# When the adjacency groups begin: the opening of a graph and transformer layer

## Chip, cores and metric

The kernel runs on one core of a Trainium2 chip. The metric is the device time of one execution in microseconds; the median of three runs is 1704.11 us (1702.36 to 1705.14).

## What is computed

The input is x, 1250 nodes of 512 features, and 41250 edges as two integer lists, sorted by destination. The reference adds two blocks to x:

```python
x = x + gnn(_layernorm(x), edge_index, W1_l, b1, W1_r, W2_l, b2, W2_r)
x = x + ffn(_layernorm(x)[None], ...)

def sage_conv(x, edge_index, W_l, b_l, W_r):
    src, dst = (edge_index[0], edge_index[1])
    agg = segment_sum(x[src], dst, num_segments=1250)
    cnt = segment_sum(ones, dst, num_segments=1250)
    return (agg / maximum(cnt, 1.0)[:, None]) @ W_l.T + b_l + x @ W_r.T

def gnn(x, ...):
    return sage_conv(relu(sage_conv(x, ..., W1_l, b1, W1_r)), ..., W2_l, b2, W2_r)
```

The feed-forward block (routed spatial and temporal attention, cross attention, an MLP) follows the graph block and is not touched by the change.

## The kernel before, in words

The 1250 nodes are ten tiles (NT) of 125 (P). Matrix products are done three times, on operands cut into a high part (rounded to the engine's fast 32-bit form) and the low remainder: hi x hi, lo x hi, hi x lo (`three`, L763 to L767).

**Adjacency groups.** The neighbour sums are done with a dense matrix AT, F[:, 0:12700], ten blocks of 125 source nodes by 1270 destinations, that holds the count of each edge. It is built in 83 groups (NG) of four columns of edges. For group g ScalarE makes two of the four one-hot tiles of the source (`squares`, L1359, and `one_hots`, L1368), VectorE the other two (L1659) and the four of the destination (L1661); TensorE multiplies them (`group`, L988) into PSUM bank g % 4, and VectorE adds the 125 x 200 result into AT two groups later (`add_group`, L1672). The tiles have four buffers, so that each engine may run up to four groups ahead of TensorE. Beside groups 0 to 39 TensorE does one quarter of a product tile each (`product_part`, x times W1_l from X0), whose rows ScalarE and VectorE take out of PSUM every fourth group (`rows_hi`, L1328, and `rows_lo`, L1579); beside groups 40 to 82 it does the product with W1_r in pieces (VectorE's `plus_bias`, L1719).

**What comes ahead of group 0.** SyncE queues every load in order: the edge lists, x in three copies of two, three and five tiles (`X_LOADS`), five small columns, then the minima and maxima of the edges to DRAM and back, a bias row and the weight units. VectorE turns the edge lists to floats, finds the block of each source node by counting how often it is at least 125 j (L1496 to L1498), and the remainder and key (L1499, L1500). TensorE transposes them (L1149), ScalarE copies them out (L1316). Then the layer norm of the ten tiles: statistics (`stat`, L1510 and L1512), ScalarE's square root (`deviation`, L1235), reciprocal and scaling (L1524, L1525), TensorE's four transposes into banks 6 and 7 (`turn`, L776), ScalarE's copy to ZT (`cols_out`, L1240). VectorE then prepares the offsets of the groups (L1533 to L1548, with the flags of special cases at the end), and X0 is cut from ZT for the whole of x: `cut_hi` on ScalarE (L1248), `cut_lo` on VectorE (L1553). The x tiles lie in F[0:5120], within AT; so POOL zeroes F[5120:12700] at the start (L592) and the first 5120 columns behind the last transpose (L723). Only then do groups start, in VectorE's and ScalarE's order. POOL also cuts each weight unit into hi and lo (`cut_unit`, L597 and L612), the first four ahead of L723; unit 4 waits until the product has used unit 0.

Of the kernel before, what the change touches and what calls it, by code (L numbers as in the profile page):

```python
# [37 lines left out]
LAG = 2  # L38
EPS = 1e-5
# [8 lines left out]
X_LOADS = [(0, 2), (2, 5), (5, NT)]  # L48
HG = NT // 2
NQ = 4  # L50
# [164 lines left out]
def gnn_ffn_program(nc, x, src, dst, weights, qkv_bias, out_bias, row_bias, ln_cols, mlp_b1,  # L215
                    router_w1, router_w2, router_b1, router_b2, out):
    with ExitStack() as ctx:
# [49 lines left out]
        XA = rows(F[:, 0:5120])  # L267
# [168 lines left out]
        def _(eng):  # L436
# [28 lines left out]
            for n, (lo, hi) in enumerate(X_LOADS):  # L465
                eng.dma_start(XA[0:P, lo:hi, :], x[lo:hi, :, :].rearrange("i p f -> p i f")).then_inc(x_in[n], 16)
# [6 lines left out]
            eng.wait_ge(e.mm, 2)  # L473
            eng.dma_start(mm_d.rearrange("m (q j) -> q m j", j=EJ), mm2.rearrange("q (m j) -> q m j", m=2)
                          ).then_inc(e.mmd, 16)
            eng.wait_ge(e.mmd, 16)
            for m in range(2):
                eng.dma_start(dbc[:, m, 0:EC], mm_d[m:m + 1, :].to_broadcast([P, EC])).then_inc(e.mmi, 16)
            load_row(0, ROWB["g2"])
            load_units(0, 16, G0)  # L480
# [7 lines left out]
            for i in range(NT):  # L488
                eng.dma_start(x_again[i], x[i, :, :]).then_inc(xa_in, 16)
# [86 lines left out]
        def _(eng):  # L576
# [15 lines left out]
            eng.memset(F[0:P, 5120:NT * TA], 0.0).then_inc(at_zero, 1)  # L592
# [169 lines left out]
        def _(eng):  # L762
# [102 lines left out]
            def product_part(J, i, k, unit, X, free, n0=0, ready=None, k0=0, since=2):  # L865
# [363 lines left out]
        def _(eng):  # L1229
# [83 lines left out]

            eng.wait_ge(e.tr, 1)
# [98 lines left out]
            cut_hi(sp["s"], lambda k: PB[:, k % 2, :], X0, True)  # L1413
# [69 lines left out]
        def _(eng):  # L1483

            for s, n in ((ln0.tr, 2), (ln0.ev, 2), (ln2.tr, 2), (ln2.ev, 2), (ln3.tr, 2),
# [10 lines left out]
            link(eng.tensor_scalar(h_f, s_f, float(P), None, ALU.is_ge))  # L1496
            for j in range(2, NT):
# [627 lines left out]
```

## Time and profile before

| what | value |
|---|---|
| median of three runs | 1704.11 us |
| the profiled execution, first to last instruction | 1696.5 us |
| first one-hot tile of VectorE | 51.94 us |
| group 12 begins on VectorE | 66.56 us |
| last one-hot tile of VectorE (group 82) | 152.8 us |
| x moves | from 2 to 24 us, 128 GB/s |

The profile is of one execution; its time is given from the first to the last instruction, 7.6 us less than the median of the runs. In rows PE is TensorE, PEld its weight loads, DVE VectorE, ACT ScalarE, POOL GpSimd, SP SyncE. All times of rows are counted from that first instruction. An engine's busy time in a window counts each instruction's own time, so that overlapping ones can reach the window's length.

### The profile page before, as it was taken

How to read it: one execution, taken by the hardware profiler on the slowest of the kernel's cores; microseconds unless marked ns; L12 is line 12 of the kernel's file. 1: busy time of each engine (PE TensorE's matmuls, PEld its weight loads, DVE VectorE, ACT ScalarE, POOL GpSimd, SP SyncE). 2: the span in 40 equal slices, each digit the busy share in tenths (PEclk: the TensorE clock that was granted, in tenths of full speed). 3: DMA queues.
4: the chain of work that ended last, by engine and by line, in shares of the span. 5: the costliest groups of instructions: out<-in, count | busy, mean ns of one | idle time of the engine just before them, and what ended most of it. 6: DMA issues, size and time to landing. Idle time of an engine off the chain costs nothing.

```text
span 1696.5 us, 26357 instructions
## 1 busy us (share of the span) xinstructions
PE 1586.5 (94%) x9714; PEld 1346.9 (79%) x9714; DVE 1136.7 (67%) x1810; ACT 874.2 (52%) x1735; POOL 745.0 (44%) x608
## 2 busy tenths in 40 slices
PE   2788999699999999999999999999999998899997
PEld 1467977588788888888788998878888887678876
DVE  7998735731788988850288885168888887843423
ACT  3796322421588888731178772158878874300100
POOL 3220222144536455233568873353546476632330
PEclk9999999799999999999999999999999999899999
DMA  3000011253021111051223222302211210110111
GB/s 101 19 26 2 26 50 57 76 193 74 1 61 31 32 32 44 20 201 57 61 61 62 58 84 99 85 1 52 41 31 32 61 63 19 38 37 26 49 37 60
DMA packets 37352, 91.62 MB, mean 54 GB/s; under 512 B 6462, under 2 KB 8980, under 8 KB 36717
## 3 DMA queue, kind: packets, MB, share of 16 engines
q1 hardware_dynamic: 37229, 89.99, 19.1%
q8 instruction: 75, 1.23, 0.3%
q14 instruction: 48, 0.39, 0.1%
HBM read 45.40 MB, written 13.86 MB: 35 GB/s over the span
## 4 chain that ended last, share of the span: by engine, by line
PE 80%; DVE 10%; ACT 5%; issue 3%; POOL 1%; DVEq 1%; DMA 0%; SPq 0%; ACTq 0%; POOLq 0%
PE ps L1092 14%; PE ps L1073 13%; PE ps L765 11%; PE ps L766 11%; PE ps L767 11%; PE ps L1058 8%; PE ps L1059 7%; PE ps L1017 1%; PE ps L1018 1%; PE ps L1108 1%; ACT F L1265 1%; ACT F L1359 1%; ACT R L1278 1%; DVE F L1661 1%; PE ps L952 1%
## 5 line engine op out<-in xcount | busy, mean ns | idle before, releaser
L1278 ACT ACTIVATE R<-ps 125x500 fp32r<-125x500 f32 (+3 forms) x632 | 291.7, 508 | 145.1 <-PE ps L1073 143.7
L1860 DVE TENSOR_REDUCE TB<-ps 125x1 f32<-125x1250 f32 (+4 forms) x240 | 299.6, 1263 | 81.8 <-PE ps L1059 56.3
L597 POOL TENSOR_TENSOR w_hi<-w_raw,zero 128x512 fp32r<-128x512 f32 x92 | 107.2, 1166 | 532.7 <-PE ps L767 284.3
L1869 DVE TENSOR_TENSOR R<-ps,R 125x500 fp32r<-125x500 f32 (+3 forms) x632 | 324.2, 570 | 10.8 <-ACT R L1278 10.8
L1265 ACT ACTIVATE F<-ps,TB 125x1250 f32<-125x1250 f32 (+4 forms) x240 | 276.1, 1157 | 90.0 <-DVE TB L1860 90.0
L1092 PE MATMUL ps<-R 125*128 125x252 f32 (+1 forms) x2080 | 288.9, 286 | 2.3 <-DVE F L1912 2.3
L1073 PE MATMUL ps<-ident,F 125*125 125x125 f32 x2040 | 258.8, 274 | 8.3 <-ACT F L1265 7.2
L1092 PEld LDWEIGHTS ps<-R 125*128 125x128 f32 x2080 | 256.0, 189 | 2.6 <-DVE R L1869 1.6
L1073 PEld LDWEIGHTS ps<-ident,F 125*125 125x125 f32 x2040 | 238.5, 189 | 11.7 <-ACT F L1265 11.3
L1058 PE MATMUL ps<-R 128*125 128x512 f32 (+5 forms) x624 | 239.7, 385 | 5.2 <-DVE R L1869 4.0
L597 POOL TENSOR_TENSOR R<-R,zero 128x1250 fp32r<-128x1250 f32 (+1 forms) x48 | 108.9, 2269 | 261.5 <-DMA R<-F 257.2
L765 PE MATMUL ps<-R,w_hi 128*128 128x512 f32 (+3 forms) x576 | 210.4, 365 | 11.3 <-POOL w_lo L612 8.6
L1059 PE MATMUL ps<-R 128*125 128x512 f32 (+5 forms) x624 | 217.4, 351 | 0.0
L766 PE MATMUL ps<-R,w_lo 128*128 128x512 f32 (+3 forms) x576 | 206.0, 358 | 0.0
L767 PE MATMUL ps<-R,w_hi 128*128 128x512 f32 (+3 forms) x576 | 205.8, 357 | 0.0
L765 PE MATMUL ps<-w_hi,R 128*125 128x512 f32 x440 | 178.9, 407 | 5.6 <-DVE F L1995 2.9
L1058 PEld LDWEIGHTS ps<-R 128*125 128x125 f32 x624 | 115.3, 185 | 82.7 <-DVE R L1869 74.6
L766 PE MATMUL ps<-w_hi,R 128*125 128x512 f32 x440 | 174.5, 397 | 0.0
L767 PE MATMUL ps<-w_lo,R 128*125 128x512 f32 x440 | 174.2, 396 | 0.0
L1584 DVE TENSOR_TENSOR F<-ps,brow 125x512 f32<-125x512 f32 x40 | 27.4, 692 | 178.4 <-PE ps L767 178.3
L765 PEld LDWEIGHTS ps<-R,w_hi 128*128 128x128 f32 x576 | 110.4, 192 | 29.2 <-POOL w_lo L612 8.8
L612 POOL TENSOR_TENSOR w_lo<-w_raw,w_hi 128x512 fp32r<-128x512 f32 x92 | 127.8, 1389 | 7.2
(211 smaller groups left out, 2411.2 us busy)
## 6 DMA issues: line engine op xcount, KB each, us to landing
R<-F SPq DMA_DIRECT2D x96, 312.5 KB, 5.2
w_raw<-in_weights SPq DMA_DIRECT2D x88, 256.0 KB, 2.6
F<-in_weights SPq DMA_DIRECT2D x3, 1024.0 KB, 8.1
x_d<-F SPq DMA_DIRECT2D x10, 250.0 KB
zt_d<-F SPq DMA_DIRECT2D x1, 2500.0 KB, 13.6
F<-zt_d SPq DMA_DIRECT2D x1, 2500.0 KB, 9.1
xt_d<-F SPq DMA_DIRECT2D x4, 625.0 KB, 3.0
qc_d<-F SPq DMA_DIRECT2D x4, 625.0 KB, 6.2
```

The costliest lines, as they stand in the source:

```text
L597: return eng.tensor_tensor(to, a, zero[0:to.shape[0], :].to_broadcast(list(to.shape)), ALU.add)
L765: eng.matmul(to, ah, bh, start=first, stop=False)
L766: eng.matmul(to, al, bh, start=False, stop=False)
L767: return eng.matmul(to, ah, bl, start=False, stop=last)
L1058: eng.matmul(piece, QSH[b][:, P * i:P * i + P], keys, start=True, stop=False)
L1059: ins = eng.matmul(piece, QSL[b][:, P * i:P * i + P], keys, start=False, stop=not diagonal)
L1073: ins = eng.transpose(ps[0:P, 3 * (n % 2) + bank, P * (j - j0):P * (j - j0) + P], PW[0:P, n % 2, P * j:P * j + P], ident[0:P, 0:P])
L1092: ins = eng.matmul(ps[:, pair_bank(m), to:to + width], VS[h % 2][:, c, :], probs(K, m, p, offset, width), start=start and p == 0, stop=sto ...
L1265: ins = eng.activation(PW[0:P, n % 2, P * first:P * first + P * blocks], flat(n % 2)[0:P, at:at + P * blocks], ACT.Exp, bias=ngm[0:P, 2 * ...
L1278: eng.activation(probs_run(K, n, 0, part, lo, hi), ps[0:P, 3 * (n % 2) + bank, P * (lo - j0):P * (hi - j0)] .rearrange("p (c t) -> p c t", ...
L1860: ins = eng.tensor_reduce(out=ngm[0:P, 2 * (n % 2) + part:2 * (n % 2) + part + 1], in_=flat(n % 2)[0:P, at:at + P * blocks], op=ALU.max, a ...
L1869: eng.tensor_tensor(probs_run(K, n, 1, part, lo, hi), ps[0:P, 3 * (n % 2) + bank, P * (lo - j0):P * (hi - j0)] .rearrange("p (c t) -> p c ...
```

## The change

- The source's block number is found with two instructions, a scaling and a rounding, in place of nine.
- x is laid out in DRAM with the 125 partitions first. Its tiles are loaded into other places (`XA`: F[15588:], F[20752:] and the bias row's buffer; tile 9 takes tile 0's place later), each copy in two parts, of 120 and 5 partitions (`PARTS`). AT is thus free from the start: ScalarE zeroes F[0:10160] in four pieces ahead of all else, POOL F[10160:12700]; POOL's second memset is gone.
- The transposed tile is cut out of PSUM (banks 4 and 5) at once: `input_hi` on ScalarE, a subtraction on VectorE. ZT, `cut_hi` and `cut_lo` of x are gone.
- Six steps of the norm (`EARLY`) stand ahead of the groups; step i is the statistics of tile i, the norm of tile i - 1 and the low part of tile i - 2. Steps 6 to 11 follow in groups 1, 3, 5, 7, 9 and 11 (`ln_slot`), ScalarE's and TensorE's parts beside them.
- Of the preparation, what only the flags need (`extents`) moves into groups 14 to 19.
- SyncE loads tiles 0 to 8 and units 0 and 1, sends the minima and maxima through DRAM, waits for tile 0's transposes, loads tile 9, units 2 and 3 and the small columns, waits for tile 8's, and goes on with the bias row and unit 4.

```diff
-X_LOADS = [(0, 2), (2, 5), (5, NT)]
+X_LOADS = [(0, 2), (2, 4), (4, 8), (9, 10)]
+EARLY = 6
+def ln_slot(step):
+    return 2 * (step - EARLY) + 1
+PARTS = [(0, 120), (120, P)]
...
-        XA = rows(F[:, 0:5120])
+        XA = ([F[0:P, 15588 + 512 * i:16100 + 512 * i] for i in range(4)]
+              + [F[0:P, 20752 + 512 * i:21264 + 512 * i] for i in range(4)] + [brow[0:P, :], F[0:P, 15588:16100]])
...
+            for n, (at, width) in enumerate(((15588, 2), (16612, 2), (20752, 4))):
+                lo, hi = X_LOADS[n]
+                for p0, p1 in PARTS:
+                    eng.dma_start(F[p0:p1, at:at + 512 * width].rearrange("p (i f) -> p i f", i=width),
+                                  x[p0:p1, lo:hi, :]).then_inc(x_in[n], 16)
+            for p0, p1 in PARTS:
+                eng.dma_start(XA[8][p0:p1, :], x[p0:p1, 8, :]).then_inc(x_in[2], 16)
+            load_units(0, 2, G0)
             eng.wait_ge(e.mm, 2)
...
+            eng.wait_ge(ln0.tr, 1)
+            for p0, p1 in PARTS:
+                eng.dma_start(XA[9][p0:p1, :], x[p0:p1, 9, :]).then_inc(x_in[3], 16)
+            load_units(2, 2, G0 + 2)
+            eng.dma_start(lncol[:], ln_cols[:, 0:6, :]).then_inc(small_in, 16)
...
+            eng.wait_ge(ln0.tr, 9)
             load_row(0, ROWB["g2"])
-            load_units(0, 16, G0)
+            load_units(4, 12, G0 + 4)
...
-                eng.dma_start(x_again[i], x[i, :, :]).then_inc(xa_in, 16)
+                eng.dma_start(x_again[i], x[:, i, :]).then_inc(xa_in, 16)
...
-            eng.memset(F[0:P, 5120:NT * TA], 0.0).then_inc(at_zero, 1)
+            eng.memset(F[0:P, 10160:12700], 0.0).then_inc(at_zero, 1)
...
-            cut_units(0, 4)
-            eng.wait_ge(ln0.tr, NT + 2)
-            eng.memset(F[0:P, 0:5120], 0.0).then_inc(at_zero, 1)
-            cut_units(4, 8)
+            cut_units(0, 8)
...
+            def turn_input(i):
+                eng.wait_ge(ln0.nrm, i + 1)
+                if i < 2:
+                    eng.wait_ge(e.ev, 2)
+                else:
+                    eng.wait_ge(sp["x"].lo, i - 1)
+                for k in range(KC):
+                    ins = eng.transpose(ps[:, 4 + i % 2, P * k:P * k + P], XA[i][:, 128 * k:128 * k + 128],
+                                        ident[0:P, 0:P])
+                ins.then_inc(ln0.tr, 1)
...
-            for i in range(NT):
-                turn(ln0, i % 2, i, XA[0:P, i, :])
+            for i in range(EARLY - 1):
+                turn_input(i)
             for g in range(NG):
                 group(g)
+                for i in range(EARLY - 1, NT):
+                    if g == ln_slot(i + 1):
+                        turn_input(i)
...
+            def zeros(part):
+                lo = 2540 * part
+                eng.activation(F[0:P, lo:lo + 2540], zero[0:P, :].to_broadcast([P, 2540]), ACT.Copy).then_inc(at_zero, 1)
+            def input_hi(i):
+                eng.wait_ge(ln0.tr, i + 1)
+                eng.activation(X0[0][:, :, P * i:P * i + P],
+                               ps[:, 4 + i % 2, 0:KC * P].rearrange("p (k t) -> p k t", k=KC), ACT.Copy
+                               ).then_inc(sp["x"].hi, 1)
+            for part in range(4):
+                zeros(part)
             eng.wait_ge(e.tr, 1)
...
-            for i in range(NT + 1):
-                if i < NT:
-                    deviation(ln0, i % 2, i)
+            for i in range(EARLY):
+                deviation(ln0, i % 2, i)
                 if i:
-                    cols_out(ln0, (i - 1) % 2, i - 1)
-            eng.wait_ge(ln0.ev, NT + 2)
-            cut_hi(sp["x"], lambda k: ZT[:, k, :], X0, False)
+                    input_hi(i - 1)
...
-            eng.wait_ge(sp["x"].lo, KC)
             squares(0)
             for g in range(NG):
                 if g + 1 < NG:
                     squares(g + 1)
                 one_hots(g)
+                for i in range(EARLY, NT + 1):
+                    if g == ln_slot(i) and i < NT:
+                        deviation(ln0, i % 2, i)
+                    if g == ln_slot(i) + 1:
+                        input_hi(i - 1)
...
-            link(eng.tensor_scalar(h_f, s_f, float(P), None, ALU.is_ge))
-            for j in range(2, NT):
-                link(eng.scalar_tensor_tensor(out=h_f, in0=s_f, scalar=float(P * j), in1=h_f, op0=ALU.is_ge, op1=ALU.add))
+            link(eng.tensor_scalar(h_f, s_f, 1.0 / P, -0.496, ALU.mult, ALU.add))
+            link(eng.tensor_scalar(h_f, h_f, ROUND, -ROUND, ALU.add, ALU.add))
...
+                if i >= 2:
+                    j = i - 2
+                    tk = slice(P * j, P * j + P)
+                    eng.wait_ge(sp["x"].hi, j + 1)
+                    eng.tensor_tensor(X0[1][:, :, tk], ps[:, 4 + j % 2, 0:KC * P].rearrange("p (k t) -> p k t", k=KC),
+                                      X0[0][:, :, tk].bitcast(F32), ALU.subtract).then_inc(sp["x"].lo, 1)
+            for i in range(EARLY):
+                input_step(i)
...
             eng.wait_ge(e.base, 5)
-            eng.wait_ge(sp["x"].lo, KC)
-            eng.wait_ge(at_zero, 3)
+            eng.wait_ge(at_zero, 6)
...
                 if g >= LAG:
                     add_group(g - LAG)
+                for i in range(EARLY, NT + 2):
+                    if g == ln_slot(i):
+                        input_step(i)
+                if 14 <= g < 20:
+                    extents(g - 14)
```

## Rows read from the trace of the kernel before

**Rows 1.** The page, its first line: the span of the profiled execution.

```profile
span 1696.5 us, 26357 instructions
```

**Rows 2.** Windows by stage: PE, PEld, DVE, ACT, POOL busy, granted clock, DMA share, GB/s.

```profile
36.00:52.00 16.00, 0.89 (x4) 0.50 (x3) 15.35 (x20) 5.93 (x8) 14.90 (x9) 1.00 0.22 66
52.00:66.50 14.50, 13.07 (x75) 9.21 (x76) 12.61 (x36) 13.66 (x39) 0.00 (x0) 1.00 0.00 1
66.50:100.00 33.50, 31.90 (x194) 20.70 (x193) 31.28 (x91) 32.81 (x91) 1.18 (x2) 1.00 0.01 2
112.00:155.00 43.00, 40.50 (x281) 31.92 (x278) 42.68 (x124) 36.85 (x100) 0.00 (x0) 1.00 0.01 3
```

**Rows 3.** Timeline of the opening: start, us, engine, line, operation [idle before <- releaser].

```profile
1.90 6.41 POOL L592 MEMSET F<- 125x7580 f32 x1
4.04 4.63 DVE L1492 CAST F<-F 110x375 f32<-110x375 int32 x1 [3.89 <-DMA F<-in_dst]
8.59 0.34 DVE L1493 CAST F<-F 110x375 f32<-110x375 int32 x1
...
9.35 4.63 DVE L1498 SCALAR_TENSOR_TENSOR F<-F 110x375 f32<-110x375 f32 x8
...
16.95 1.28 ACT L1316 ACT_TABLE_LOAD   x1 [16.95 <-PE ps L1149]
...
20.92 0.17 DVE L1524 RECIPROCAL sd<-sd 125x1 f32<-125x1 f32 x1 [2.85 <-ACT sd L1235]
...
51.94 0.29 DVE L1659 TENSOR_TENSOR F<-TB 125x256 bf16<-125x256 bf16 x1 [0.38 <-POOL F L723]
```

**Rows 4.** Windows, a stretch in which only x moves.

```profile
8.00:12.00 4.00, 0.00 (x0) 0.00 (x0) 3.79 (x8) 0.00 (x0) 0.45 (x2) 1.00 0.33 128
```

**Rows 5.** Groups of instructions, 0 to 52 us: count | busy us, mean ns | idle before.

```profile
L776 PE MATMUL ps<-ident,F 125*128 125x125 f32 x40 | 11.0, 429 | 9.1 <-DVE F L1525 9.0
L1553 DVE TENSOR_TENSOR R<-F,R 128x1250 fp32r<-128x1250 f32 x4 | 7.2, 1866 | 0.0
...
L1510 DVE BATCH_NORM_STATS2 stats<-F 125x6 f32<-125x512 f32 x10 | 6.9, 686 | 0.0
...
L1240 ACT ACTIVATE F<-ps 128x500 f32<-128x500 f32 x10 | 5.9, 591 | 9.1 <-PE ps L776 9.1
L1525 DVE TENSOR_SCALAR F<-F,mv,sd 125x512 f32<-125x512 f32 x10 | 5.5, 547 | 0.4
L1248 ACT ACTIVATE R<-F 128x1250 fp32r<-128x1250 f32 x4 | 4.7, 1236 | 0.0
...
L1541 DVE TENSOR_SCALAR TB<-TB 125x332 bf16<-125x332 f32 x2 | 2.1, 1027 | 0.0
...
L1512 DVE BATCH_NORM_AGGREGATE mv<-stats 125x2 f32<-125x6 f32 x10 | 1.8, 182 | 1.9 <-DVE stats L1510 0.6
...
L1524 DVE RECIPROCAL sd<-sd 125x1 f32<-125x1 f32 x10 | 1.4, 137 | 3.3 <-ACT sd L1235 3.3
```

**Rows 6.** Timeline of VectorE in the groups: L1659 opens one, L1579 is rows_lo.

```profile
61.82 0.28 DVE L1659 TENSOR_TENSOR F<-TB 125x256 bf16<-125x256 bf16 x1
...
62.78 0.28 DVE L1659 TENSOR_TENSOR F<-TB 125x256 bf16<-125x256 bf16 x1
...
64.99 0.69 DVE L1579 TENSOR_TENSOR R<-ps,R 125x512 fp32r<-125x512 f32 x1 [0.20 <-ACT R L1328]
...
66.56 0.28 DVE L1659 TENSOR_TENSOR F<-TB 125x256 bf16<-125x256 bf16 x1
...
69.84 0.69 DVE L1579 TENSOR_TENSOR R<-ps,R 125x512 fp32r<-125x512 f32 x1 [0.32 <-ACT R L1328]
```

**Rows 7.** Timeline of TensorE: the four matmuls of the first three groups.

```profile
53.39 0.85 PE L988 MATMUL ps<-F 125*128 125x200 bf16 x4 [16.50 <-ACT F L1368]
...
55.36 0.89 PE L988 MATMUL ps<-F 125*128 125x200 bf16 x4
...
57.15 0.52 PE L988 MATMUL ps<-F 125*128 125x200 bf16 x4
```

More of the change, by code:

```diff
@@ L387, in gnn_ffn_program @@
         ln_names = "var std nrm tr ev lk"
-        ln0, ln2, ln3 = (Sems(sem, n, ln_names) for n in ("lnx", "lnz", "lnm"))
+        ln0 = Sems(sem, "lnx", "var std nrm tr lk")
+        ln2, ln3 = (Sems(sem, n, ln_names) for n in ("lnz", "lnm"))
         y_norm, y_ready = sem("y_norm"), sem("y_ready")
-        x_in = [sem(f"x_in{i}") for i in range(3)]
+        x_in = [sem(f"x_in{i}") for i in range(len(X_LOADS))]
         ce = Sems(sem, "cut_end", "hi lo")
@@ L767, in three, with turn @@
                 return eng.matmul(to, ah, bl, start=False, stop=last)
-            def turn(L, b, i, source=None):
+            def turn(L, b, i):
                 eng.wait_ge(L.nrm, i + 1)
@@ L863, in continue_product, with product_part @@
                     cols_part(K, 1, KC - 1).then_inc(w_used, 1)
-            def product_part(J, i, k, unit, X, free, n0=0, ready=None, k0=0, since=2):
+            def product_part(J, i, k, unit, X, free, n0=0, ready=None, since=2):
                 if k == 0 and (not isinstance(n0, int) or n0 + i >= since):
@@ L871, in product_part @@
                     eng.wait_ge(w_split, 2 * (unit + k) + 2)
-                    if ready is not None:
-                        eng.wait_ge(ready, k0 + k + 1)
+                if k == 0 and ready is not None:
+                    eng.wait_ge(ready, i + 1)
                 ins = three(ps[0:P, 6 + i % 2, :], X[0][:, k, tk], X[1][:, k, tk],
@@ L1410, in _ @@
             eng.activation(rt[:, 20:21], zero[:], ACT.Exp)
-            cut_hi(sp["s"], lambda k: PB[:, k % 2, :], X0, True)
+            cut_hi(sp["s"], lambda k: PB[:, k % 2, :], X0)
             eng.wait_ge(biasq, 1)
@@ L1483, in _ @@
         def _(eng):
-            for s, n in ((ln0.tr, 2), (ln0.ev, 2), (ln2.tr, 2), (ln2.ev, 2), (ln3.tr, 2),
+            for s, n in ((ln2.tr, 2), (ln2.ev, 2), (ln3.tr, 2),
                          (ln3.ev, 2), (ag[1].pe, 2), (ag[1].dv, 2)):
@@ L1514, in _, with input_step @@
             c = Chain(eng, ln0.lk)
-            for i in range(NT + 1):
+            def input_step(i):
                 if i < NT:
@@ L1524, in _ @@
                     c(eng.reciprocal(sd[0:P, b, 1:2], sd[0:P, b, 0:1]))
-                    eng.tensor_scalar(XA[0:P, i - 1, :], XA[0:P, i - 1, :], mv[0:P, b, 0:1], sd[0:P, b, 1:2],
+                    eng.tensor_scalar(XA[i - 1], XA[i - 1], mv[0:P, b, 0:1], sd[0:P, b, 1:2],
                                       ALU.subtract, ALU.mult).then_inc(ln0.nrm, 1)
+                if i >= 2:
[6 more added lines that the diff above has]
+                input_step(i)
             eng.wait_ge(const_ok, 12)
+            eng.wait_ge(e.ev, 2)
+            lo4 = loT.rearrange("p (g c) -> p g c", c=EG)
+            for u in range(2):
+                eng.tensor_scalar(lo_b[:, :, :, u], lo4[:, :, EA:EG], -1.0, None, ALU.mult).then_inc(e.base, 1)
             eng.wait_ge(e.mmi, 32)
-            eng.wait_ge(e.ev, 2)
             four = dbc.rearrange("p m (g c) -> p m g c", c=EG)
             link(eng.tensor_reduce(out=lowest, in_=four[:, 0, :, :], op=ALU.min, axis=AX.X))
-            link(eng.tensor_reduce(out=highest, in_=four[:, 1, :, :], op=ALU.max, axis=AX.X))
             link(eng.tensor_scalar(ten, lowest, float(NT), None, ALU.mult))
@@ L1537, in _, with extents @@
             link(eng.tensor_tensor(key4, key4, ten.unsqueeze(2).to_broadcast([P, NG, EG]), ALU.subtract))
[L1538 removed]
             for u in range(2):
[L1540 removed]
                 eng.tensor_scalar(key_b[:, :, :, u], key4, 1.0, None, ALU.mult).then_inc(e.base, 1)
             eng.tensor_scalar(first_d, lowest[0:1, :], 1.0, None, ALU.mult).then_inc(e.base, 1)
[L1543 to L1553 removed]
+            def extents(step):
+                if step == 0:
+                    link(eng.tensor_reduce(out=highest, in_=four[:, 1, :, :], op=ALU.max, axis=AX.X))
+                elif step == 1:
+                    link(eng.tensor_tensor(spans, highest[0:1, :], lowest[0:1, :], ALU.subtract))
+                elif step == 2:
+                    link(eng.tensor_reduce(out=top[:, 1:2], in_=spans, op=ALU.max, axis=AX.X))
+                elif step == 3:
+                    link(eng.tensor_tensor(above, highest[0:1, 0:NG - 8], lowest[0:1, 8:NG], ALU.is_ge))
+                elif step == 4:
+                    link(eng.tensor_reduce(out=top[:, 0:1], in_=above, op=ALU.max, axis=AX.X))
+                else:
+                    for k in range(2):
+                        eng.tensor_scalar(flags[:, k:k + 1], top[:, k:k + 1], 1.0, None, ALU.mult).then_inc(e.flags, 1)
             def cut_affine(S, w, b, X, stored=False):
```

41 lines of the change are left out of this document (12 added, 29 removed).

## The prediction

> **What bounds the kernel now.** I read the page first: span 1696.5 us [rows 1], which is 7.6 us less than the median of the runs, 1704.1 us; the sums below are made on the span and carried over to the median, since nothing around the span is touched. Next the windows by stage [rows 2]. They show three stages in the part that changes. Up to 52 us no engine does the adjacency groups: from 36 to 52 us VectorE is busy 15.4 of 16 us, beside a POOL that is busy 14.9. From 66.5 to 100 us ScalarE is busy 32.8 of 33.5 us, TensorE 31.9, VectorE 31.3: the groups 12 to 39 are held by ScalarE, with little slack anywhere. From 112 to 155 us VectorE is the bound (42.7 of 43). The timeline of the opening [rows 3] tells why the first group waits until 51.94 us: VectorE does everything in order (edge lists, ten tiles of norm, preparation, cut into hi and lo), with ScalarE's start in between.
>
> **The edge lists.** POOL's memset of 7580 columns runs from 1.90 to 8.31 us and the first cast, which starts at 4.04 us, ends 0.36 us behind it: 4.63 us, where the second cast, alike in size, took 0.34 [rows 3]. The change leaves POOL 2540 of these columns, a third, 2.15 us by the same rate, so it ends at 4.05 us and the cast should take 0.34 us. The SBUF page of the Trainium skill ("SBUF: two separate sides") states that such a VectorE instruction and a POOL instruction hold one pair of ports in turn, the loser waiting for the whole instruction; the cast agrees with that.
>
> The nine instructions of the division by 125 (one compare and the eight of L1498, 0.58 us apart [rows 3]) become two of the compare's kind, for which I take a cast's 0.37 us from start to start. So VectorE has two casts and two more such (4 x 0.37), then l_f, k_f, minimum and maximum (4 x 0.57), and is at the statistics at 4.04 + 1.5 + 2.3 = 7.8 us instead of 16.1. Two tiles of statistics take 1.9 us: 9.7 us.
>
> **ScalarE's start.** VectorE cannot use all of this. ScalarE now begins with the zeroing of 10160 columns in four pieces. Nearest row: four activations of 1250 columns (L1248) in 4.7 us [rows 5], 1.17 each; 2540 columns by length 2.4, less the part that does not grow, 2.3. POOL's constants come ahead of its 1.90 us memset, so ScalarE starts near 1.2 us, loads its table (1.28 [rows 3]) and ends the zeros at 1.2 + 1.3 + 9.2 = 11.7 us. In the kernel before, from that table load to the first reciprocal there were 20.92 - 16.95 = 3.97 us [rows 3]; without the table load 2.7 are left. The first reciprocal starts at 14.4 us instead of 20.92: 6.5 us earlier, with VectorE waiting 4.7 us ahead of it. Bounds: 0.5 us less or 2 more for the zeros.
>
> **Six early tiles.** A tile of norm costs VectorE 0.69 + 0.18 + 0.14 + 0.55 = 1.56 us [rows 5]; the cut of a tile out of PSUM adds one subtraction of 500 columns, 0.64 us by the 512-column one of L1579 (0.69, less the overlap) [rows 6]. TensorE's four transposes (1.10 us a tile) and ScalarE's copy (0.59) [rows 5] lie beside the next tile's 2.20 us. From 14.4: 0.7 us to end tile 0, four steps of 2.20, 0.3 for the first cut's wait: 24.2 us. POOL's cuts of weight units 0 to 3, which stood between 36 and 48 us, move into this stage, since the weights no longer queue behind ten slow tiles. The nearest row for what that does to a norm's tensor_scalar is L1541, 1.03 us beside POOL [rows 5] against about 0.4 for its size: 0 to 0.6 a tile, 0 to 3 us in all. I take 0.7, nearer the low end, since POOL must pause between units 1 and 2 for weights that are loaded only behind tile 0's transposes. 24.9 us.
>
> **The loads.** The nine tiles of x (2.30 MB) must be there by tile 4, at 19 us. Before, x moved at 128 GB/s with 0.33 of the 16 engines busy [rows 4]: 5.3 engines at 24 GB/s. The bounds are this same 128 and 15 engines at that rate, 360 GB/s; I take 320, since 125 rows part evenly over five engines and 120 over fifteen: x in by 11 us and the first two weights by 13. The minimum and maximum then go through DRAM by about 18 us, ahead of their use at 25. SP's two new waits (on the transposes of tiles 0 and 8) have behind them tile 9, units 2 and 3 and the small columns, and then the bias row and units 4 on; the first are needed at group 2 and tile 9 at group 7, the columns at group 41, unit 4 at group 36, so I cost them nothing. The DMA page of the Trainium skill ("Why a DMA increments its semaphore by 16 and not by 1") states that a copy is split over the largest number up to 16 that divides both slowest dimensions; 125 gives 5, with which the 0.33 agrees, and 120 gives 15, which no row here shows.
>
> **Preparation.** Nine instructions remain ahead of the first group. Low end: 0.34 each by the cast, 3.1 us. High end: VectorE's 15.35 us in 36 to 52 less cut_lo's 7.2 [rows 2, 5] is 8.1 us for some fifteen, 0.54 each, 4.9 us. POOL should be done with unit 3 near 25.5 us, so I take 3.6: the first one-hot starts at **28.5 us** instead of 51.94, 23.4 us earlier. cut_lo (7.2), cut_hi and the second POOL memset are gone with it.
>
> **The tiles that ride along.** VectorE pays again here. One group costs it 0.96 us (61.82 to 62.78 [rows 6]). Groups 0 to 11 now hold 12 x 0.96 = 11.5, four steps of 2.20 = 8.8, two part steps of 1.3 and 0.64, and two rows_lo at 0.64: 23.5 us. Before, group 12 began 66.56 - 51.94 = 14.6 us behind group 0 [rows 6]. That gives back **8.9 us**. TensorE's part (at most 12 x 1.21 by the pace below and five times 1.10: 20 us) and ScalarE's (12 x 1.21, five copies of 0.59 and four small square roots: under 19) fit beside it. The transposes of a tile stand in TensorE's order between a group and its product and wait for VectorE's norm; VectorE does not wait for them in turn until two groups later. I take 1 us for TensorE's slow start (below); bounds 0 and 3.
>
> **Extents.** Seven small instructions, of 0.14 to 0.34 us by the smallest rows [rows 3, 5], 1.7 us in the middle, move into groups 14 to 19. There ScalarE sets the pace, 4.85 us for four groups (64.99 to 69.84 [rows 6]), where VectorE needs 4 x 0.96 + 0.61 = 4.45. By group 39 that slack is 2.8 us, so they cost nothing; uncovered 1.7. From group 40 on, the VectorE-bound rest, the far groups and all behind them are unchanged; the strided x_again reads have the same 125 runs of 2 KB.
>
> **Sum.** 23.4 - 8.9 - 1.0 = 13.5 us: 1704.1 - 13.5 = **1690.5 us**. Low end: zeros, norms and preparation at their low ends (1.7), no slow start (1), slack left behind the extents (1.1) and 1 for the runs' spread: 1685.5. High end: preparation +1.3, norms +2.3, start +2, extents +1.7 and 1 for the spread: 1699.
>
> **Rivals.**
>
> A, the loads stay slow: at 128 GB/s x ends at 22 us, the weights and the extremes queue behind it, the broadcast lands near 31.5 us and preparation ends at 34.5. Gain 17.4 - 9.9 = 7.5: 1696.5 us. For it: 128 GB/s is what the trace has for x; against it: the dimension is changed.
>
> B, the round trip of a riding tile is not hidden: TensorE's 1.10 and ScalarE's 0.59 are added for each of five tiles, 8.5 us: 1699. For it: ScalarE's order has one_hots between the two; against it: the two groups of lead.
>
> C, VectorE and POOL block each other through the whole early stage: each of five norms waits for one whole cut of POOL (1.3 us: eight in its 14.9 us of 36 to 52 less 4.3 for the second memset at the rate of the first [rows 2, 3]) and preparation takes 4.9: 6.5 - 0.7 + 1.3 = 7.1 us more, 1697.6. The cast speaks for it, POOL's pauses for the weights against. The rule of the SBUF page, named above, would make it so.
>
> D, the kernel gets slower: TensorE stays at its slow rate. The first group with its product took 53.39 to 55.36 = 1.97 us [rows 7], against at most 4.85 / 4 = 1.21 later; the granted clock reads 1.00 (the 2.4 GHz level) from 52 us on [rows 2], so only the durations tell. If the riding tiles' waits kept that rate through group 39, the first 12 groups would need 12 x 1.97 + 5.5 = 29.1 (5.6 more) and 28 later ones 0.76 more each, 21.3: against a gain of 14.5 without the slow start, 12.4 slower, 1716.5. It decides from the 12th group behind the riding ones. Against it: at 1.97 us a group TensorE has no pause left, and in such work its group of four went from 0.85 and 0.89 to 0.52 us at the third [rows 7].
>
> **How the numbers follow.** Forecast 0.72; A 0.08; B 0.08; C 0.06; D 0.04; the rest 0.02. The range 1685.5 to 1699 takes in the forecast's bounds, A and C, and most of B. About 0.2% (3.4 us) is what a measurement here tells from no change: below 1700.7 lie the forecast, A, C and most of B, 0.92; within it the tail of B, 0.04; D is slower, 0.04.
>
> **What would show it.** First one-hot of VectorE near 28.5 us; first cast 0.34 us; four zeros of 2.3 us ending near 11.7; first reciprocal near 14.4 with VectorE idle ahead of it; DMA share above 0.8 while x moves; 23 to 25 us from group 0 to group 12; the same 4.85 us for four groups behind. A first one-hot past 33 us, or 30 us for twelve groups, would make the prediction wrong.

## The result, and the profile after the change

The changed kernel takes 1691.07 us (median of four runs, 1689.98 to 1692.12), the kernel before 1704.62 us in the same comparison (1702.36 to 1705.51). The ratio is 0.9924, with an interval of 0.9908 to 0.9941: 13.5 us less, as much as the forecast's sum.

The page, its first line:

```profile
span 1688.2 us, 26367 instructions
```

This execution's own time is 1689.98 us, so 1.8 us lie around the span. The span is only 8.3 us below that of [rows 1], while the median fell by 13.5. With the same 1.8 us the profiled execution of before would stand at 1698.3, below each timed run of before in this comparison: it was a quick one. The landmarks inside the traces carry less of it (two executions of the kernel before differ by up to 0.8 us there, see below), and the rest of this text reads them. All are starts on VectorE, in us from the first instruction; a group is taken from its first one-hot tile, so that the last is 152.62 here where the table ahead of the prediction has 152.8:

| | first reciprocal | first one-hot | group 12 | group 40 | last one-hot |
|---|---|---|---|---|---|
| before | 20.92 | 51.94 | 66.56 | 100.61 | 152.62 |
| after | 13.55 | 29.37 | 53.80 | 87.49 | 139.83 |
| gain | 7.4 | 22.6 | 12.8 | 13.1 | 12.8 |

At the last one-hot of the adjacency groups the changed kernel is 12.8 us ahead. From there to the end of the span before took 1543.9 us and after 1548.4, in code that the change does not reach.

The timeline of the opening after the change (start, us, engine, line, operation, [idle before <- releaser]); it answers to [rows 3]:

```profile
0.75 1.28 ACT L1349 ACT_TABLE_LOAD   x1 [0.75 <-PEq L2177]
2.04 8.95 ACT L1349 ACTIVATE F<-zero 125x2540 f32<-125x2540 f32 x4
4.30 0.36 DVE L1539 CAST F<-F 110x375 f32<-110x375 int32 x1 [4.16 <-DMA F<-in_dst]
7.82 0.69 DVE L1556 BATCH_NORM_STATS2 stats<-F 125x6 f32<-125x512 f32 x1
11.93 1.28 ACT L1268 ACT_TABLE_LOAD   x1
13.55 0.16 DVE L1572 RECIPROCAL sd<-sd 125x1 f32<-125x1 f32 x1 [3.75 <-ACT sd L1268]
16.59 1.04 POOL L618 TENSOR_TENSOR w_hi<-w_raw,zero 128x512 fp32r<-128x512 f32 x1 [12.34 <-DMA w_raw<-in_weights]
17.71 1.26 POOL L633 TENSOR_TENSOR w_lo<-w_raw,w_hi 128x512 fp32r<-128x512 f32 x1
17.79 1.46 DVE L1573 TENSOR_SCALAR F<-F,mv,sd 125x512 f32<-125x512 f32 x1
...
23.37 0.55 DVE L1573 TENSOR_SCALAR F<-F,mv,sd 125x512 f32<-125x512 f32 x1
...
25.40 0.50 DVE L1592 TENSOR_REDUCE TB<-F 125x83 f32<-125x332 f32 x1 [0.41 <-DMA F<-mm_d]
26.71 1.44 DVE L1597 TENSOR_SCALAR TB<-TB 125x332 bf16<-125x332 f32 x2
26.81 1.13 POOL L618 TENSOR_TENSOR w_hi<-w_raw,zero 128x512 fp32r<-128x512 f32 x1 [5.31 <-DMA w_raw<-in_weights]
28.02 1.26 POOL L633 TENSOR_TENSOR w_lo<-w_raw,w_hi 128x512 fp32r<-128x512 f32 x1
28.05 1.28 DVE L1598 TENSOR_SCALAR TB<-TB 1x83 int32<-1x83 f32 x1
29.24 1.04 POOL L618 TENSOR_TENSOR w_hi<-w_raw,zero 128x512 fp32r<-128x512 f32 x1
29.37 1.06 DVE L1717 TENSOR_TENSOR F<-TB 125x256 bf16<-125x256 bf16 x1
30.36 1.68 POOL L633 TENSOR_TENSOR w_lo<-w_raw,w_hi 128x512 fp32r<-128x512 f32 x1
30.84 1.35 DVE L1717 TENSOR_TENSOR F<-TB 125x256 bf16<-125x256 bf16 x1
```

The first cast, which now starts behind the end of POOL's shorter memset, takes 0.36 us, the zeros end at 10.99, and VectorE waits 3.75 us for ScalarE ahead of the first reciprocal. Lower down stands what was not foreseen in this size. Read the end of each VectorE row against the POOL row beside it: 17.79 + 1.46 = 19.25 behind 18.97; 26.71 + 1.44 = 28.15 behind 27.94; 28.05 + 1.28 = 29.33 behind 29.28; 29.37 + 1.06 = 30.43 behind 30.28; 30.84 + 1.35 = 32.19 behind 32.04. Each ends 0.05 to 0.28 us behind the end of a cut of POOL's, however small it is itself: L1598 works on one partition. Alone these instructions take 0.55, 0.60 (two), 0.18 and 0.29 us (below). POOL waits too: the cut that starts at 30.36, together with a VectorE instruction of 0.56 us, takes 1.68 us, and others of its kind 1.26.

Windows of the same kernel (PE, PEld, DVE, ACT, POOL busy, granted clock, DMA share, GB/s): three while loads arrive, the riding stage, the groups 12 to 40. They answer to [rows 4] and [rows 2]:

```profile
2.00:4.00 2.00, 0.00 (x0) 0.00 (x0) 0.00 (x0) 1.99 (x2) 2.00 (x1) 1.00 0.82 265
8.00:10.00 2.00, 0.59 (x3) 0.32 (x2) 1.51 (x4) 2.00 (x2) 0.00 (x0) 1.00 1.08 242
12.00:14.00 2.00, 0.00 (x0) 0.00 (x0) 0.42 (x2) 1.69 (x3) 0.00 (x0) 1.00 0.94 204
29.37:53.80 24.43, 17.84 (x103) 11.76 (x104) 23.65 (x61) 16.02 (x45) 2.59 (x2) 1.00 0.11 33
53.80:87.49 33.69, 31.02 (x191) 20.49 (x190) 33.10 (x99) 31.79 (x88) 1.79 (x2) 1.00 0.00 1
```

The share of busy DMA engines went from 0.33 to about 1, the rate only from 128 GB/s to between 204 and 265. In the groups 12 to 40 VectorE is now the full engine (33.10 of 33.69), where before it was ScalarE [rows 2].

### The profile page after: what moved, and what is told of

Its sections match the earlier page's. It is cut to its first block, busy times and chain, and to the rows that moved or that the text cites. A ratio compares the mean times of both kernels' runs of the same rounds, so it can differ in the third digit from the quotient of the medians.

```text
span 1688.2 us, 26367 instructions
## 1 busy us (share of the span) xinstructions
PE 1587.5 (94%) x9714; PEld 1348.0 (80%) x9714; DVE 1127.2 (67%) x1809; ACT 877.8 (52%) x1735; POOL 737.1 (44%) x607
## 4 chain that ended last, share of the span: by engine, by line
PE 80%; DVE 8%; ACT 5%; issue 3%; POOL 2%; DMA 1%; DVEq 0%; SPq 0%; ACTq 0%; POOLq 0%
PE ps L1122 14%; PE ps L1103 13%; PE ps L783 11%; PE ps L784 11%; PE ps L785 11%; PE ps L1088 8%; PE ps L1089 7%; PE ps L1138 1%; ACT F L1402 1%; ACT F L1297 1%; ACT F L1411 1%; PE ps L1047 1%; PE ps L1048 1%; PE ps L982 1%; PE ps L988 1%
## 5 line engine op out<-in xcount | busy, mean ns | idle before, releaser
L783 PE MATMUL ps<-R,w_hi 128*128 128x512 f32 (+3 forms) x576 | 211.3, 367 | 12.8 <-POOL w_lo L633 10.0
## 6 DMA issues: line engine op xcount, KB each, us to landing
zt_d<-F SPq DMA_DIRECT2D x1, 2500.0 KB, 14.4
```

The lines of the kernel that those rows point to most:

```text
L783: eng.matmul(to, ah, bh, start=first, stop=False)
```

## The experiments

Each starts from the changed kernel; one is the kernel before, and the last two add up earlier edits. Line numbers shift by a few between kernels; the operation tells which line it is. Their times scatter by some 2 us, as much as most effects here, so that the landmarks decide. Each is read from one execution, and 0.8 us of it can be that execution's own. Groups 40 to 82 took 52.0 to 53.2 us with the same code, so that the start of group 40 (87.49 in the changed kernel) is given beside the last one-hot where the two differ.

**The nine division instructions back.** It asks whether the shorter start of VectorE was worth its time, or whether ScalarE's start covers it.

```diff
-            link(eng.tensor_scalar(h_f, s_f, 1.0 / P, -0.496, ALU.mult, ALU.add))
-            link(eng.tensor_scalar(h_f, h_f, ROUND, -ROUND, ALU.add, ALU.add))
+            link(eng.tensor_scalar(h_f, s_f, float(P), None, ALU.is_ge))
+            for j in range(2, NT):
+                link(eng.scalar_tensor_tensor(out=h_f, in0=s_f, scalar=float(P * j), in1=h_f, op0=ALU.is_ge, op1=ALU.add))
```

> The changed kernel with the nine instructions of the division by 125 put back (4.2 us more of VectorE). Theory S (ScalarE's zeros, copies and table load set the first reciprocal, at 13.55 us, and VectorE waits 3.75 us for it): the transposed edge lists are ready near 12.8 instead of 8.6 us, the first reciprocal near 15.2, first one-hot near 31, time near 1692.7. Rival V (every microsecond of VectorE ahead of the groups counts): first reciprocal near 17.8, time near 1695.3.

Measured: 1690.46 us (1689.4 to 1694.05), ratio 0.9916 (0.989 to 0.9942). First reciprocal at 15.47, first one-hot at 31.41: 2 us later each, as theory S has it. But group 12 begins at 54.02, only 0.2 us later than in the changed kernel, and the last one-hot at 139.72: the time that theory S gave, 1692.7, did not come. Timeline of VectorE:

```profile
15.47 0.16 DVE L1573 RECIPROCAL sd<-sd 125x1 f32<-125x1 f32 x1 [1.52 <-ACT sd L1268]
...
28.88 2.41 DVE L1598 TENSOR_SCALAR TB<-TB 125x332 bf16<-125x332 f32 x2
31.20 0.18 DVE L1599 TENSOR_SCALAR TB<-TB 1x83 int32<-1x83 f32 x1
31.41 0.29 DVE L1718 TENSOR_TENSOR F<-TB 125x256 bf16<-125x256 bf16 x1
```

The wait for ScalarE shrinks from 3.75 to 1.52 us; the rest is the delay. POOL's last cut ends at 31.1 here, so the small instructions and the one-hots behind it are free again (0.18, 0.29): VectorE arrives later, and the 1.8 us that these two one-hots lost in the changed kernel are not lost. While POOL's cuts stand where they do, the new division by itself is worth nothing at the end of this stage.

**Each copy of x in one part, of 125 partitions.** Rival A asked for it.

```diff
-PARTS = [(0, 120), (120, P)]
+PARTS = [(0, P)]
...
-                eng.wait_ge(x_in[n], 64 if n == 2 else 32)
+                eng.wait_ge(x_in[n], 32 if n == 2 else 16)
```

> The changed kernel with each copy of x in one part of 125 partitions. Theory A of the prediction (125 partitions run on 5 of 16 DMA engines): x at 128 GB/s, DMA share 0.33, tile 4 late by some 3 us, the minima and maxima through DRAM near 31 us or later, first one-hot near 35, time near 1697. Rival (the loads are hidden either way): first one-hot within 1 us of 29.4 and time within 1 us of 1691.1.

Measured: 1695.57 us (1693.95 to 1699.92), ratio 0.9953 (0.9938 to 0.9968); the last one-hot at 148.29, 8.5 us later than with two parts. A window of its loads, then waits of VectorE:

```profile
4.00:8.00 4.00, 1.19 (x6) 1.22 (x6) 3.43 (x8) 4.00 (x3) 0.25 (x2) 1.00 0.31 112
```

```profile
25.26 0.69 DVE L1556 BATCH_NORM_STATS2 stats<-F 125x6 f32<-125x512 f32 x1 [5.55 <-DMA brow<-in_x]
...
34.80 0.50 DVE L1592 TENSOR_REDUCE TB<-F 125x83 f32<-125x332 f32 x1 [4.07 <-DMA F<-mm_d]
```

The share is 0.31 again. VectorE waits 5.55 us for the copy of tiles 4 to 8, of which tile 8 lands last, and 4.07 for the extremes (the minima and maxima of the edges). Rival A's mechanism exists; the split in 120 and 5 partitions removes it, and with the rest of the change in place it is worth 8.5 of the 12.8 us (7.8 of 13.1 at group 40). What the other parts are worth, cutting X0 out of PSUM and freeing AT among them, was not tried one by one.

By "DMA: Bandwidth & Descriptors" of the Trainium skill ("Why a DMA increments its semaphore by 16 and not by 1") a copy runs on the largest number of engines up to 16 that divides the slowest dimension of both sides, which is five for 125 rows and fifteen for 120. The share of 0.31 here (5 of 16) agrees, and the 0.82 to 1.08 of the changed kernel lie around 15 of 16 (0.94).

**All ten tiles ahead of the groups.** It asks what riding along is worth.

```diff
-EARLY = 6
+EARLY = 10
```

> The changed kernel with all ten tiles of the norm ahead of the groups (only two part steps ride). Theory V (VectorE does the same work in either order and is the bound in both places): first one-hot near 29.4 + 4 x 2.2 = 38, group 12 near 38 + 16.5 = 54.7 instead of 53.8, last one-hot within 1.5 us of 139.8, time 1691 to 1692.5. Rival O (the gain is the overlap of riding tiles with the groups): the 8.9 us come on top, group 12 near 62, time near 1700.

Measured: 1687.78 us (1685.74 to 1687.89), ratio 0.9903 (0.9877 to 0.9928). First one-hot at 35.39 (6.0 later), group 12 at 50.76 (3.0 earlier), group 40 at 84.78 (2.7 earlier), last one-hot at 138.00 (1.8 earlier). Neither theory nor rival is met: without riding tiles the kernel is ahead. VectorE's rows:

```profile
32.91 0.56 DVE L1589 TENSOR_SCALAR TB<-TB 125x166 bf16<-125x166 f32 x2
...
34.68 0.60 DVE L1597 TENSOR_SCALAR TB<-TB 125x332 bf16<-125x332 f32 x2
35.17 0.18 DVE L1598 TENSOR_SCALAR TB<-TB 1x83 int32<-1x83 f32 x1
35.39 0.29 DVE L1717 TENSOR_TENSOR F<-TB 125x256 bf16<-125x256 bf16 x1
```

Preparation lies behind POOL's cuts, which end at 31.4, and takes 2.5 us where it took 4.95 (24.42 to 29.37). The four tiles took 9.3 us ahead (23.58 to 32.91), of which two of their norms lost 0.7 to cuts (1.03 and 0.81 us instead of 0.55): 8.6 undisturbed. Among the groups they cost 7.2: twelve groups take 15.37 us here, and 22.57 with the tiles and without POOL's cuts (next run). So riding gains 1.4 us. It lost more than that by bringing the preparation and the one-hots beside POOL: of the 5.1 us that VectorE lost to cuts in the changed kernel (added up below) 1.2 are left here, all on norms.

**The extents back ahead of the first group.** The prediction had them for nothing in the groups 14 to 19.

```diff
+            for step in range(6):
+                extents(step)
             eng.wait_ge(e.base, 5)
...
-                if 14 <= g < 20:
-                    extents(g - 14)
```

> The changed kernel with the six steps of the extents put back ahead of group 0. Theory (in groups 14 to 19 they lie in the slack that ScalarE's pace leaves VectorE, ahead of group 0 they do not): first one-hot and last one-hot later by 1.7 to 3, time 1692.8 to 1694. Rival (VectorE pays for them in either place): last one-hot within 0.5 us of 139.8, time near 1691.

Measured: 1688.30 us (1685.8 to 1691.28), ratio 0.9908 (0.9879 to 0.9937). First one-hot at 31.63, group 12 at 54.20, and the last one-hot at 138.43, 1.4 us earlier than in the changed kernel (group 40 at 86.41, 1.1 earlier). Neither expectation holds: the theory had it later, the rival unchanged. Windows of group 0 to 12 and 12 to 40:

```profile
31.63:54.20 22.57, 17.75 (x103) 12.12 (x104) 21.79 (x62) 16.01 (x45) 0.00 (x0) 1.00 0.12 36
54.20:86.41 32.21, 30.85 (x191) 20.43 (x190) 31.48 (x93) 31.59 (x88) 1.80 (x2) 1.00 0.00 1
```

Two readings. The first twelve groups take 22.57 us instead of 24.43: the difference, 1.86, is that of the two blocked one-hots (0.77 + 1.06 us over their 0.29); the cuts now meet the extents instead. And groups 12 to 40 take 32.21 instead of 33.69, 1.5 us less, where VectorE is busy for 1.6 us less: the extents were on the path.

**A shorter start of ScalarE.** Square root's table is loaded first (the copies that make zeros run with it too), and the zeros come in pieces of 1270 columns, three of them between the early tiles (the first 10160 columns still end ahead of group 0).

```diff
-                lo = 2540 * part
+                lo = 1270 * part
...
-            for part in range(4):
+            eng.activation(rt[:, 20:21], zero[:], ACT.Sqrt)
+            for part in range(5):
                 zeros(part)
...
+                if 1 <= i <= 3:
+                    zeros(4 + i)
```

> The changed kernel with a shorter start of ScalarE: the table of the square root is loaded first, so that there is one load, and three of eight pieces of the zeroing follow the early tiles. Theory S: first reciprocal near 10.1 us instead of 13.55. Theory M (the minima and maxima, which land only at 25.4 us, then stand ahead of the preparation): VectorE waits some 3.5 us for them, the first one-hot moves by under 1 us, time near 1690.5. Rival (they are no bound): first one-hot near 26, time near 1687.7.

Measured: 1688.51 us (1688.08 to 1690.2), ratio 0.9907 (0.9876 to 0.9938). First reciprocal at 10.0 (3.5 earlier), first one-hot at 27.25 (2.1 earlier), last at 138.19 (1.6 earlier). VectorE:

```profile
25.23 0.50 DVE L1595 TENSOR_REDUCE TB<-F 125x83 f32<-125x332 f32 x1 [3.48 <-DMA F<-mm_d]
```

Nearly all of the 3.5 us go into this wait: the extremes land at 25.2 us whenever VectorE comes. So theory M's wait is there, but the first one-hot moved by more than the 1 us that it allowed: what is gained there comes from the preparation, whose last instructions meet no cut (2.0 us from this row to the first one-hot instead of 4.0).

**The same, with the extremes sent ahead of the third copy of x and the weights last.**

```diff
                 if n == 2:
+                    eng.wait_ge(e.mm, 2)
+                    eng.dma_start(mm_d.rearrange("m (q j) -> q m j", j=EJ), mm2.rearrange("q (m j) -> q m j", m=2)
+                                  ).then_inc(e.mmd, 16)
...
-            load_units(0, 2, G0)
-            eng.wait_ge(e.mm, 2)
-            eng.dma_start(mm_d.rearrange("m (q j) -> q m j", j=EJ), mm2.rearrange("q (m j) -> q m j", m=2)
-                          ).then_inc(e.mmd, 16)
             eng.wait_ge(e.mmd, 16)
...
+            load_units(0, 2, G0)
```

> As the run before, and the minima and maxima are written to DRAM ahead of tiles 4 to 8 and read back ahead of weight units 0 and 1. Theory M: the wait for them is gone, first one-hot near 26, time near 1687.7. Rival (the weights, now later, and POOL's cuts of them beside the preparation are next): first one-hot 27.5 to 29, time 1689 to 1691.

Measured: 1687.30 us (1685.49 to 1690.84), ratio 0.9905 (0.9871 to 0.9939); first one-hot at 29.91, last at 139.96, no better than the changed kernel, and the first one-hot is later than theory and rival had it. VectorE's timeline, with the first cut of POOL:

```profile
18.57 0.69 DVE L1560 BATCH_NORM_STATS2 stats<-F 125x6 f32<-125x512 f32 x1 [3.57 <-DMA brow<-in_x]
...
23.34 0.49 DVE L1596 TENSOR_REDUCE TB<-F 125x83 f32<-125x332 f32 x1
26.31 2.38 DVE L1601 TENSOR_SCALAR TB<-TB 125x332 bf16<-125x332 f32 x2
28.59 1.28 DVE L1602 TENSOR_SCALAR TB<-TB 1x83 int32<-1x83 f32 x1
```

```profile
22.53 1.04 POOL L619 TENSOR_TENSOR w_hi<-w_raw,zero 128x512 fp32r<-128x512 f32 x1 [18.29 <-DMA w_raw<-in_weights]
```

The wait for the extremes is gone. A wait of 3.57 us for tiles 4 to 8, now later in the queue, stands in its place, and the weights land at 22.5, so that all of POOL's cuts fall beside the preparation and the first one-hots. Three costs, of which one edit removed one and raised two.

**POOL's cuts of the first four units down to two columns.**

```diff
+            eng.wait_ge(e.mm, 2)
+            eng.memset(w_hi[:].bitcast(F32), 0.0).then_inc(const_ok, 1)
+            eng.memset(w_lo[:].bitcast(F32), 0.0).then_inc(const_ok, 1)
+            eng.wait_ge(const_ok, 14)
...
+                n = 2 if isinstance(u, int) and u < 4 else 512
-                hi_part(w_hi[:, s, :], w_raw[:, s % 2, :]).then_inc(w_split, 1)
+                hi_part(w_hi[:, s, 0:n], w_raw[:, s % 2, 0:n]).then_inc(w_split, 1)
...
-                eng.tensor_tensor(w_lo[:, s, :], w_raw[:, s % 2, :], w_hi[:, s, :].bitcast(F32), ALU.subtract
+                eng.tensor_tensor(w_lo[:, s, 0:n], w_raw[:, s % 2, 0:n], w_hi[:, s, 0:n].bitcast(F32), ALU.subtract
```

This kernel leaves out nearly all of the first product, so that its output is not the layer's; TensorE's instructions stay. POOL's two memsets that make the rest of the weights zero run from 8.19 to 11.73 us, beside statistics that keep their 0.69 us.

> The changed kernel, in which the cuts of weight units 0 to 3 touch only two columns (the rest of these weights is zero, so the first product is left out in effect). Theory C of the prediction, in part (VectorE's norms, preparation and first one-hots wait for POOL's cuts): no instruction of VectorE ahead of group 2 above its usual length, 5 to 6 us less: first one-hot near 26.5, group 12 near 48.5, time near 1685.5. Rival (the waits are covered by ScalarE or the loads): under 1.5 us less.

Measured: 1685.29 us (1683.14 to 1687.72), ratio 0.9889 (0.9856 to 0.9922); first one-hot at 27.38, group 12 at 49.97, last one-hot at 135.91: 3.9 us earlier, more than the rival allows and less than the 5 to 6 of the theory. VectorE:

```profile
25.32 0.50 DVE L1597 TENSOR_REDUCE TB<-F 125x83 f32<-125x332 f32 x1 [1.60 <-DMA F<-mm_d]
...
26.63 0.60 DVE L1602 TENSOR_SCALAR TB<-TB 125x332 bf16<-125x332 f32 x2
27.13 0.21 DVE L1603 TENSOR_SCALAR TB<-TB 1x83 int32<-1x83 f32 x1
27.38 0.29 DVE L1722 TENSOR_TENSOR F<-TB 125x256 bf16<-125x256 bf16 x1
```

All norms are 0.55 us now. The blocking in the changed kernel, added up over its six places (0.91 and 0.38 on norms, 0.84 and 1.10 on the preparation, 0.77 and 1.06 on one-hots), is 5.1 us; the wait for the extremes grows from 0.41 to 1.60 and takes 1.2 back: 3.9, as measured.

**The kernel before, once more.**

> The kernel before, profiled once more. If the profiled execution shown ahead of the prediction was a quick one of its kind, this one's span is 1700 to 1704 us and its first and last one-hot tiles stand within 0.5 us of 51.9 and 152.6; the rest of the difference lies behind the groups. If spans stand 7.6 us under the times, its span is near 1697.

Measured: span 1698.8, time 1700.6, first one-hot at 51.86, group 12 at 67.38, last one-hot at 153.38. The span lies between the two expectations, and the last one-hot moved by more than 0.5 us. So 0.8 us of a landmark can be an execution's own, and 1.8 us lie around the span of this one too.

**Ten tiles ahead with the shorter start.** The two edits shown above together (eight pieces of zeros, three of them later, where the expectation speaks of ten and five).

> All ten tiles ahead of the groups (as in the run with ten) together with the shorter start of ScalarE (square root's table first, the zeros in ten shorter pieces, five of them later). Theory: in the changed kernel the shorter start was worth 3.5 us at the first reciprocal and 2.1 us at the first one-hot, because VectorE then stood 3.5 us for the extremes, which land at 25.4 us; with ten tiles VectorE reaches the preparation at about 29.4 us (32.9 less 3.5), behind that landing, so all 3.5 us arrive: first one-hot at 31.9, last one-hot at 134.5 (138.0 less 3.5), 5.3 us ahead of the changed kernel, and a time of about 1684.3 us. Rival: GpSimd's cuts of the third and fourth unit, which end at about 32 us, now meet the preparation and the first one-hots instead of the norms and take back 1.3 to 1.9 us: last one-hot at 136 or later, a time of about 1686.

Measured: 1685.42 us (1684.03 to 1687.23) against 1701.67 of before in that comparison, ratio 0.9911 (0.9895 to 0.9928). First one-hot at 32.86, group 12 at 48.23, group 40 at 82.25, last one-hot at 134.56, 5.3 us ahead of the changed kernel; the span is 1682.2. The last one-hot is the theory's number, but not by its steps: at the first one-hot and at group 40 the kernel is 2.5 us ahead of the run with ten tiles, not 3.5, and the rest comes from groups 40 to 82, which took 53.2 us in that execution and 52.3 in this one. By the first one-hot it is between theory (31.9) and rival (33.5): POOL's late cuts met a norm (0.92 instead of 0.55) and one short instruction of the preparation (0.81 instead of 0.20), which takes back 1.0 us where the rival has 1.3 to 1.9, and the wait for the extremes is gone, as the theory has it.

**The same with the extents ahead.** The edit shown above, added.

> The run above with the six extents steps of VectorE ahead of the first group too, so that no work but the closing and the late norms of nothing rides in the groups. Theory: riding is not free on VectorE, groups 12 to 40 lasted 33.7 us with the extents among them and 32.2 us with them ahead, and ahead they cost 2.3 us less what they take of GpSimd's blocking cuts; where the cuts are met by the extents: 1.4 us earlier at the last one-hot than the run above (133.1 if that has 134.5), as it was with six tiles. Rival: with ten tiles ahead there is no cut left for the extents to meet, so they cost 2.3 us ahead and give back 1.5 us behind: the last one-hot is 0.8 us later than in the run above. Either way the time stays within 1.5 us of the run above.

Measured: 1686.28 us (1685.09 to 1689.87), ratio 0.9910 (0.9894 to 0.9927). First one-hot at 34.77, last at 136.59: 2.0 us later than without this edit. The rival has the direction, but its 1.5 us behind did not come back. Groups 12 to 40, first with the extents among them, then with the extents ahead:

```profile
48.23:82.25 34.02, 32.27 (x198) 21.23 (x198) 33.16 (x99) 33.34 (x93) 1.79 (x2) 1.00 0.00 1
```

```profile
50.21:84.23 34.02, 32.42 (x198) 21.21 (x197) 31.83 (x92) 33.33 (x93) 1.79 (x2) 1.00 0.00 1
```

VectorE has 1.33 us less to do and the stretch is as long: ScalarE, 33.3 of 34.02 in both, sets it. With ten tiles ahead the extents are free among the groups; with six they were not.

## Why the prediction held, and where it missed

The forecast, 1690.5 us, stands 0.6 us from the median and well inside the range. Its main step held: the groups begin 22.6 us earlier (23.4 forecast), and the riding tiles give 9.8 of that back (9.9). Several smaller steps did not hold, and that the sum is so close is luck: their errors cancelled.

- **ScalarE's start** held: statistics at 7.82 (7.8), zeros ended 10.99 (11.7), first reciprocal 13.55 (14.4).
- **Six early tiles** ended at 24.42 (24.9). The blocking of two norms was 1.3 us where 0.7 stood; the earlier start paid for it. Then the preparation made the first one-hot 0.9 us late (29.37, 28.5).
- **The loads** were mis-sized. "I take 320" GB/s, measured 204 to 265: x was not in by 11, the first weights landed at 16.6 instead of 13, the extremes at 25.4 instead of 18. The write of the extremes (first row) let the read back (second row) go only 9.2 us later:

```profile
7.93 0.33 SPq L484 DMA_DIRECT2D mm_d<-F  x1
...
17.08 0.68 SPq L488 DMA_DIRECT2D F<-mm_d  x2
...
19.82 2.06 SPq L452 DMA_DIRECT2D w_raw<-in_weights  x2
```

  It stands on the same queue behind x and the weights; issued ahead of tiles 4 to 8, in the run that sends the extremes first, it took 2.8 us (7.74 to 10.55). VectorE's wait for the extremes is 0.41 us in the changed kernel, and 3.5 when its start is shorter. SyncE waits as well, so that units 2 and 3 (third row) are issued only at 19.82.
- **POOL beside the preparation** failed. "POOL should be done with unit 3 near 25.5 us": it was done at 32.04, since units 2 and 3 are loaded later than supposed, as the step before shows. Preparation took 4.95 us, as the high end had it, not 3.6: about 2.5 of its own (as with ten tiles, less than the low end of 3.1), 1.9 of blocking and 0.4 for the extremes. The first two one-hots lost 1.8 us more. Rival C's mechanism was there, in places that neither it nor the forecast named, at 5.1 us in all; its time, 1697.6, did not come. The cuts of two columns and the rows above bear it out. "SBUF — State Buffer" of the Trainium skill ("SBUF: two separate sides") has VectorE and GpSimd take a shared pair of ports as a lock, for which the loser waits through the whole instruction. The trace agrees: VectorE's rows end 0.05 to 0.28 us behind POOL's. The change did not touch a later place of the same kind: from 87.49 to 96.5 us seven one-hot instructions of groups 40 to 43 meet the cuts of units 4 to 7 and lose 5.2 us together (the first takes 1.09 us and ends 0.15 behind the cut that ends at 88.43), while VectorE is busy throughout.
- **The tiles that ride along**: 24.43 us from group 0 to 12 against 24.5, but by other terms. The slow start of TensorE, 1 us in the sum, did not show in the time: its groups of four took 0.82, 0.89 and 0.50 us, much as before [rows 7], but VectorE was the bound. Undisturbed the twelve groups took 22.57 us, and the 1.8 us of blocked one-hots filled the place. TensorE was busy 17.8 of 24.4 us, ScalarE 16.0, VectorE 23.65. So rivals B and D, which made TensorE or the round trip the bound, are out.
- **Extents at nothing** failed. The slack was taken from a stretch where ScalarE sets the pace [rows 6]. Behind the riding stage ScalarE has worked ahead (88 instructions left for groups 12 to 40, not 93), VectorE sets the pace, and each of its instructions is on the path: 1.5 us. By the rows of `rows_lo` four groups take 4.44 us there, VectorE's own need, and not the same 4.85 that the prediction named as a sign; only at the end of the stretch does VectorE wait for ScalarE again, and 4.85 is back:

```profile
72.07 0.67 DVE L1637 TENSOR_TENSOR R<-ps,R 125x512 fp32r<-125x512 f32 x1
...
76.51 0.67 DVE L1637 TENSOR_TENSOR R<-ps,R 125x512 fp32r<-125x512 f32 x1
...
85.82 0.69 DVE L1637 TENSOR_TENSOR R<-ps,R 125x512 fp32r<-125x512 f32 x1 [0.31 <-ACT R L1371]
```

  This unforeseen lead hid the miss: the stretch took 33.7 us with the extents, 0.4 less than before (34.06), and 32.2 without. The last two runs show the same instructions free where ScalarE is the bound.
- **From span to median**: of the 7.6 us between them, 1.8 lie around the span; the rest is scatter between executions. Carrying the gain over as a difference made that harmless.

What stays open: groups 40 to 82 took 52.0 to 53.2 us in these runs with the same code (in three of them, all above 52.9, VectorE once waits 0.60 to 0.69 us for a product of TensorE), and the part behind the last one-hot 1543.9 to 1552.6. The last stretch of the changed kernel and of the last run, by windows of the same work:

```profile
987.00:1688.20 701.20, 668.99 (x4028) 566.44 (x4026) 445.33 (x608) 312.11 (x576) 327.80 (x254) 0.99 0.18 48
```

```profile
984.00:1688.10 704.10, 671.75 (x4022) 569.04 (x4020) 445.91 (x608) 312.20 (x576) 324.11 (x254) 0.98 0.17 48
```

The longer one has the lower mean granted clock. What lowers it in one execution and not in the next was not tried. By times alone the version with ten tiles and the shorter start is not told from the changed kernel (the intervals of the two ratios overlap); by the landmarks it is 5.3 us ahead.

## What to carry to other kernels

Work that rides along is free only while another engine sets the pace, and riding itself can change which engine that is: read the windows of the stretch as it will be, not as it was. When one wait is shortened, ask what lands next; here three covers (ScalarE's start, the extremes, POOL's cuts) lay within 4 us of each other. The shorter start gave 3.5 us at the first reciprocal and 1.8 at group 40, the early tiles 2.7 there, and both together 5.2, a little more than their sum. And read durations against the other engine's ends: a 0.2 us instruction that takes 1.3 us is waiting, though the trace calls it busy.

## What was not expected of the hardware

At a DMA share of 0.82 to 1.08 the loads moved 204 to 265 GB/s, where a share of 0.33 had moved 128 [rows 4]: 2.5 to 3.3 times the share, 1.6 to 2.1 times the bytes. The length of the rows is not the reason. By the records of single packets, one of 8 KB took 0.57 us in the changed kernel (9 to 12 us, 14 GB/s in each engine) and 0.31 us with the copies in one part (15 to 20 us, 26 GB/s), where fewer engines moved at once. A write of the extremes behind x and two weight units on one queue took 9.2 us from its issue to the issue of what waited for it, and 2.8 us behind four tiles alone. And an instruction of 83 elements on one partition lost 1.1 us to a cut of POOL's, while statistics (16.70 us, 0.68, in the changed kernel) and reductions (23.34 us, 0.49, where the extremes went first) kept their durations beside such cuts.
